# Gate weights spread over the partitions by DMA, and weighted on GpSimd

**Trace summary.** The page is one execution under the profiler, slowest core; times in us unless marked ns, Lnnn a source line. Parts: engine busy times, 40 slices in busy tenths (PEclk is TensorE's granted clock), DMA queues, the critical chain, the costliest instruction groups (busy, mean ns, idle before and its releaser), DMA issues.

```text
span 154.1 us, 4542 instructions; the slowest of 8 cores (152.8 to 154.1 us)
## 1 busy us (share of the span) xinstructions
PE 144.0 (93%) x1762; PEld 112.6 (73%) x1762; DVE 117.5 (76%) x318; ACT 97.1 (63%) x242; POOL 63.9 (41%) x88
## 2 busy tenths in 40 slices
PE   5999899999999999999998999899999999999970
PEld 4866366676577877878765776678989798999960
DVE  2777999697975877775899779717998797787663
ACT  3338699777667877855989899715449545343310
POOL 6288579799999995499011000020110000010001
PEclk9999999999999999999999999999999999999999
DMA  3011123004689007500000000000000000001001
GB/s 96 9 10 50 55 83 89 13 0 141 155 183 277 5 4 176 117 0 4 2 0 4 0 4 2 4 4 0 0 4 0 2 0 6 0 0 38 0 0 34
DMA packets 7039, 6.07 MB, mean 39 GB/s; under 512 B 739, under 2 KB 6378, under 8 KB 7018
## 3 DMA queue, kind: packets, MB, share of 16 engines
q1 hardware_dynamic: 6640, 5.64, 14.5%
q10 hardware_dynamic: 378, 0.14, 0.4%
HBM read 5.01 MB, written 0.77 MB: 38 GB/s over the span
## 4 chain that ended last, share of the span: by engine, by line
PE 56%; issue 15%; ACT 12%; DVE 11%; POOL 4%; POOLq 1%; DVEq 0%; ACTq 0%
PE T L1080 10%; PE O L1241 8%; ACT probs L991 8%; PE S L1214 6%; PE S L1205 5%; DVE neg_max L726 4%; PE T L1318 4%; PE S L1288 3%; PE S L1289 2%; PE S L1290 2%; POOL qp L510 2%; PE T L1096 2%; PE Y L1173 1%; DVE probsT L733 1%; PE Y L1089 1%
## 5 line engine op out<-in xcount | busy, mean ns | idle before, releaser
L726 DVE TENSOR_REDUCE neg_max<-S 128x1 f32<-128x512 f32 x64 | 41.1, 685 | 12.4 <-PE S L1214 11.9
L991 ACT ACTIVATE probs<-S,neg_max 128x512 f32<-128x512 f32 x64 | 43.5, 691 | 2.8 <-DVE neg_max L726 2.7
L1080 PE MATMUL T<-ident,probs 128*128 128x128 f32 x256 | 33.7, 273 | 0.9 <-ACT probsT L999 0.6
L1080 PEld LDWEIGHTS T<-ident,probs 128*128 128x128 f32 x256 | 28.6, 141 | 2.2 <-issue 0.9
L999 ACT ACTIVATE probsT<-T 128x512 f32<-128x512 f32 x35 | 20.8, 600 | 14.0 <-PE T L1080 13.6
L481 POOL TENSOR_TENSOR stats<-stats,mhalf 128x2 f32<-128x2 f32 (+1 forms) x7 | 5.2, 746 | 57.3 <-DVE stats L615 57.3
L1038 ACT ACTIVATE act<-S,late_cols 128x256 f32<-128x256 f32 x30 | 14.2, 475 | 18.4 <-PE S L1290 17.4
L1205 PE MATMUL S<-k_stack,qc 96*32 96x512 f16 (+11 forms) x320 | 20.2, 340 | 1.0 <-ACT k_stack L982 0.4
L733 DVE COPY probsT<-T 128x512 f32<-128x512 f32 x29 | 19.8, 682 | 1.0 <-PE T L1080 1.0
L1214 PE MATMUL S<-toep,qp 128*128 128x264 f16 (+23 forms) x128 | 18.5, 267 | 0.0
L843 DVE SCALAR_TENSOR_TENSOR h_sb<-S,late_cols,act 128x256 f32<-128x256 f32 x30 | 14.5, 484 | 5.2 <-PE O L1318 3.8
(11 more groups left out here) (209 smaller groups left out, 220.6 us busy)
## 6 DMA issues: line engine op xcount, KB each, us to landing
toep<-embedding_lines_dram SPq DMA_DIRECT2D x2, 192.0 KB
k_stack<-splits_dram SPq DMA_DIRECT2D x3, 128.0 KB, 2.5
q_stack<-splits_dram SPq DMA_DIRECT2D x3, 96.0 KB, 2.2
x_in<-in_L_attn_x SPq DMA_DIRECT2D x1, 256.0 KB, 3.4
splits_dram<-h_sb SPq DMA_DIRECT2D x1, 256.0 KB, 2.1
out_dram<-xn SPq DMA_DIRECT2D x2, 128.0 KB, 1.8
splits_dram<-act SPq DMA_DIRECT2D x1, 192.0 KB, 2.5
w<-in_L_ffn_sw SPq DMA_DIRECT2D x2, 64.0 KB, 3.0
```

The source lines that it names most:

```text
L726: V.tensor_reduce(neg_max[:, t:t + 1], S[t % NS][:, :], AX, ALU.max, negate=True).then_inc(s_m, 1)
L991: A.activation(probs[:, t % NE, :], S[t % NS][:, :], ACT.Exp, bias=neg_max[:, t:t + 1], accum_out=sums[:, t:t + 1]).then_inc(s_e, 1)
L1080: last = pe.transpose(bank[:, t * P:(t + 1) * P], src[:, t, :], ident[:, :])
```

**Starting point.**

| | before |
|---|---|
| time, median of 3 (us) | 155.71 (155.2 to 155.98) |
| the profiled execution's own time (us) | 155.87 |
| its span on the slowest core (us) | 154.1 (cores: 152.8 to 154.1) |
| PE busy | 144.0 us, 93% |
| DVE busy | 117.5 us, 76% |
| ACT busy | 97.1 us, 63% |
| POOL busy | 63.9 us, 41% |
| 105 to 110 us: PE, DVE, ACT, POOL busy (us) | 5.00, 4.67, 2.58, 0.70 |
| 140 to 145 us: PE, DVE, ACT, POOL busy (us) | 5.00, 3.42, 1.90, 0.00 |
| DMA, highest of the 40 slices | 277 GB/s |

**Reference program.**

```python
# x: (8, 512, 128); a sandwich of normed attention and normed experts
x = x + layernorm(attention(layernorm(x)))      # 16 heads of 8, relative positions
x = x + layernorm(ffn(layernorm(x)))

def ffn(xf):                                    # 32 experts of 64, 4 of them per token
    scores = softmax(xf @ gw + gb)
    # keep 4 of 8 groups of experts by the sum of their two best scores, then the 4 best experts
    cw = zeros(T, 32).at[arange(T)[:, None], indices].add(scores[indices])
    for e in range(32):
        h = silu(xf @ w1[e] + b1[e]) * (xf @ w3[e] + b3[e])
        y += cw[:, e:e + 1] * (h @ w2[e] + b2[e])
    z = silu(xf @ sw1 + sb1) * (xf @ sw3 + sb3) @ sw2 + sb2     # the shared expert
    return y + z
```

**Patch.** These go: the selection table that spread the weights, the split of the transposed gate weights into two float16 parts, the matmul per block and its two PSUM banks. ScalarE now copies the transposed gate weights in float32 once per half. The sync engine stores them to DRAM (32 rows of 256 values) and loads them back in five pieces of 1, 3, 4, 4 and 4 blocks, each row read by 64 partitions. GpSimd multiplies the silu by them in place (`weight_silu`); VectorE does so for the very last block alone. Six banks take inputs instead of four. The gate weights of half 0 are transposed at step 1 of the last mixing of values instead of step 7, those of half 1 at block 13 instead of 17, with the gate's steps drawn together.

```diff
@@ -71,17 +72,18 @@
           sums=37, spread=40, attn_out=44, attn=45, project=47, norms=48, normedT=54, normedT_out=54, low=55,
           logits=56, logit_max=57, gate_exp=58, gate=59)
 
-BY = dict(spread=4, weightsT0=7, divide=1, project=2, norms=2, rstd1=3, rstd2=5, normedT=8, normedT_out=8, low=8,
-          logits=9, logit_max=8, gate_exp=9, gate=9, weightsT=17,
+BY = dict(spread=4, weightsT0=1, divide=1, project=2, norms=2, rstd1=3, rstd2=5, normedT=8, normedT_out=8, low=8,
+          logits=9, logit_max=8, gate_exp=9, gate=9, weightsT=13,
           output=20, rstd3=22)
 NORM_STEPS = {2: 4, 3: 2, 4: 2, 5: 2}
-GATE_ALSO = {9: 3, 10: 2, 11: 1, 12: 1, 13: 1, 14: 2}
+GATE_ALSO = {9: 3, 10: 2, 11: 2, 12: 2}
 GATE_STEPS = {t: 1 for t in range(59, TILES + LAG)}
 EARLY = 1
 ALSO_ACT = (47, 49, 59)
 PIECES = 6
 WARM = (3, 5, 1, 1, 2, 5)
-NA13 = 4
+NA13 = 6
+CHUNKS = (0, 1, 4, 8, 12, 16)
 CW_SCALE = 4096.0
 BIAS_SCALE = 2048.0
 ABSENT, GONE = -1.0, -2.0
@@ -215,10 +214,11 @@
 
         keys_full = act1[:, 0:2, :].rearrange("p a n -> p (a n)")
         q_split = act1[:, 2:4, :].rearrange("p a n -> p (a n)").bitcast(F16).rearrange("p (k n) -> p k n", k=2)
-        k_split = h_sb[:, :, :].rearrange("p a n -> p (a n)").bitcast(F16) \
+        k_split = h_sb[:, 0:4, :].rearrange("p a n -> p (a n)").bitcast(F16) \
             .rearrange("p (s k n) -> p s k n", s=2, k=2)
 
 
+        cw_spread = probsT[:, 0, :, :].rearrange("p a b -> p (a b)").rearrange("p (k n) -> p k n", n=HN)
         scratch = probsT[:, 1, :, :].rearrange("p a b -> p (a b)")
         w_nat = scratch[:, 0:512].rearrange("p (n e) -> p n e", n=4)
         bias_rows = scratch[0:NA, 512:512 + P]
@@ -235,7 +235,7 @@
         Q_B, QS_B, QA_B, K_B, KS_B, REST_B = S[2], S[0], [S[0], S[2]], T[1], [T[0], S[1], O, Y], S[3]
         ROWS_B, REL_B, WARM_B = [O, O, Y, Y], S[1], [T[0]] * 4 + [S[2]] * 2
         XT_B = [S[3], Y]
-        A13, C, CW, YE = [S[1], S[2], S[0], O], [T[0], S[3]], [S[3], Y], [T[1], O]
+        A13, CW, YE = [S[1], S[2], S[0], T[0], S[3], O], [S[3], Y], [T[1], O]
         CW_HI, CW_ROWS = 2 * EXPERTS, 3 * EXPERTS
 
         s_x = sem("x_loaded")
@@ -323,13 +322,12 @@
         s_ge = sem("gate_exp_ready")
         s_cw = sem("gate_weights_ready")
         s_cwp = sem("gate_weightsT_in_psum")
-        s_cwt = sem("gate_weightsT_ready")
-        s_cwh = sem("gate_weightsT_high")
-        s_cwb = sem("gate_weightsT_for_biases")
+        s_cwb = sem("gate_weightsT_ready")
+        s_cws = sem("gate_weightsT_stored")
+        s_cwl = [sem(f"gate_weights_spread{q}") for q in range(len(CHUNKS) - 1)]
         s_w13 = sem("expert_weights_split")
         s_pool = sem("gpsimd_steps")
         s_ab = sem("expert_inputs_ready")
-        s_c = sem("expert_weights_spread")
         s_silu = sem("silu_ready")
         s_g = sem("silu_weighted")
         s_h = sem("hidden_ready")
@@ -337,18 +335,23 @@
         s_out = sem("out_ready")
         s_stored = sem("out_stored")
 
-        N_MASK = 18
+        N_MASK = 17
         N_TABLES = 9
         block = ctx.enter_context(nc.Block())
 
         x_v = x.rearrange("b (t p) d -> p (b t) d", p=P)
         line_store = nc.dram_tensor("embedding_lines_dram", [2, 2, DK, 2, LINE], F16, kind="Internal").ap()
         split_store = nc.dram_tensor("splits_dram", [2, P, 2, SEQ], F16, kind="Internal").ap()
+        cw_store = nc.dram_tensor("gate_weights_dram", [HALVES, EXPERTS, HN], F32, kind="Internal").ap()
         out_v = out.rearrange("b (t p) d -> p (b t) d", p=P)
 
-        def spread_blocks(m):
+        def weighted(m):
 
             return m - m // NB
+
+        def chunk_of(k):
+
+            return max(q for q in range(len(CHUNKS) - 1) if CHUNKS[q] < k)
 
         def block_of(m):
 
@@ -437,6 +440,20 @@
             sp.wait_ge(s_w13, 1)
             load_w13(sw3, w3, s_w3)
             for n in range(HALVES):
+                sp.wait_ge(s_cwb, n + 1)
+                sp.dma_start(cw_store[n, :, :], cwT[CW_HI:CW_ROWS, half(n)]).then_inc(s_cws, 16)
+                sp.wait_ge(s_cws, 16 * (n + 1))
+                if n == 0:
+                    sp.wait_ge(s_pv, HALVES + 1)
+                for q, (first, end) in enumerate(zip(CHUNKS, CHUNKS[1:])):
+                    if n:
+                        sp.wait_ge(s_cwl[q], 32 * n)
+                    for e in range(2):
+                        src = bass.AP(cw_store.tensor, (n * EXPERTS + 2 * first + e) * HN,
+                                      [[0, INTER], [2 * HN, end - first], [1, HN]])
+                        sp.dma_start(cw_spread[e * INTER:(e + 1) * INTER, n * BLOCKS + first:n * BLOCKS + end, :],
+                                     src).then_inc(s_cwl[q], 16)
+            for n in range(HALVES):
                 sp.wait_ge(s_out, n + 1)
                 sp.dma_start(out_v[:, blocks(n), :], y_tok[:, blocks(n), :]).then_inc(s_stored, 16)
             sp.wait_ge(s_stored, 16 * HALVES)
@@ -485,7 +502,6 @@
             pool.wait_ge(s_xn1, NT)
             mask(pool.memset(v_pad[:, :, :], 0.0))
             mask(pool.memset(rows[:, 0, :], 0.0))
-            mask(pool.memset(cwT_hl[CW_HI:, :], 0.0))
             mask(pool.memset(cwT[:, :], 0.0))
             mask(pool.memset(cwT[0:1, :], 1.0))
             mask(pool.memset(gt[:, :, :, :], 0.0))
@@ -564,10 +580,7 @@
             left_keys()
             content_queries(tiles_of(2))
             pool.tensor_copy(spread[:, :].rearrange("p (h d) -> p h d", d=DK),
-                             headmask[:, :].unsqueeze(2).to_broadcast([P, HEADS, DK]))
-            pool.wait_ge(s_eye, 1)
-            pool.tensor_copy(bc_sel[:, :, :], eye32[:, :].unsqueeze(2).to_broadcast([P, EXPERTS, INTER])) \
-                .then_inc(s_sel, 1)
+                             headmask[:, :].unsqueeze(2).to_broadcast([P, HEADS, DK])).then_inc(s_sel, 1)
             content_queries(tiles_of(3))
             pool.wait_ge(s_qr2, 3)
             position_queries(2, tiles_of(2))
@@ -579,10 +592,25 @@
             for n in (1, 2):
                 rstd(n, blocks(0), 1)
             reciprocals_by_query(1)
-            for n in (1, 2):
-                rstd(n, blocks(1), 2)
-            for n in range(HALVES):
-                rstd(3, blocks(n), n + 1)
+
+            def weight_silu(m):
+
+                n, k = block_of(m)
+                at = act1[:, buffer(m), :]
+                pool.wait_ge(s_silu, m + 1)
+                pool.wait_ge(s_cwl[chunk_of(k)], 32 * (n + 1))
+                pool.tensor_tensor(out=at, in0=at, in1=cw_spread[:, n * BLOCKS + k - 1, :], op=ALU.mult) \
+                    .then_inc(s_g, 1)
+
+            for m in range(HALVES * NB):
+                if block_of(m)[1] and m != LAST:
+                    weight_silu(m)
+                for n in (1, 2):
+                    if m == BY[f"rstd{n}"]:
+                        rstd(n, blocks(1), 2)
+                if m == BY["rstd3"]:
+                    rstd(3, blocks(0), 1)
+            rstd(3, blocks(1), 2)
 
         @block.vector
         def _(dve):
@@ -718,8 +746,6 @@
             V.tensor_copy(k_stack[:, 3, RIGHT, :], KS_B[3][0:STACK, :]).then_inc(s_ksv, 1)
             early_position(1)
             low_queries(1, slice(P, SEQ), REST_B[:, 0:SEQ - P])
-            V.tensor_reduce(eye32[:, :], ident[:, :].rearrange("p (g e) -> p e g", e=EXPERTS), AX,
-                            ALU.add).then_inc(s_eye, 1)
 
             def row_max(t):
                 dve.wait_ge(s_s, t + 1)
@@ -821,22 +847,18 @@
                                                   ALU.is_equal, ALU.mult)
                 last.then_inc(s_cw, 1)
 
-            def weightsT(n):
-                dve.wait_ge(s_cwh, n + 1)
-                at = slice(EXPERTS, CW_HI)
-                V.scalar_tensor_tensor(cwT_hl[at, half(n)], CW[n][at, 0:HN], CW_SCALE, cwT_hl[at, half(n)], ALU.mult,
-                                       ALU.subtract).then_inc(s_cwt, 1)
-
             def hidden(m):
 
                 k, a, last = block_of(m)[1], buffer(m), last_in(m)
-                dve.wait_ge(s_silu, m + 1)
-                if k:
-                    n = spread_blocks(m)
-                    dve.wait_ge(s_c, n)
-                    V.scalar_tensor_tensor(act1[:, a, :], C[n % 2][:, 0:HN], 1.0 / CW_SCALE, act1[:, a, :], ALU.mult,
-                                           ALU.mult).then_inc(s_g, 1)
-                    dve.wait_ge(s_g, n)
+                if k and m != LAST:
+                    dve.wait_ge(s_g, weighted(m))
+                else:
+                    dve.wait_ge(s_silu, m + 1)
+                if m == LAST:
+                    dve.wait_ge(s_cwl[chunk_of(k)], 32 * HALVES)
+                    V.tensor_tensor(act1[:, a, :], act1[:, a, :], cw_spread[:, HALVES * BLOCKS - 1, :],
+                                    ALU.mult).then_inc(s_g, 1)
+                    dve.wait_ge(s_g, weighted(m))
                 if last is not None:
                     dve.wait_ge(s_y, last + 1)
```

(28 more changed lines are left out.)

**Effect.** New time over old: 1.038, so slower.

| | before | after |
|---|---|---|
| time, median of 4 (us) | 155.45 (155.15 to 155.98) | 161.95 (160.39 to 162.44) |
| ratio | | 1.038 (1.034 to 1.042) |
| span of the slowest core in the profile (us) | 154.1 | 158.4 (cores: 154.9 to 158.4) |
| mean granted clock of TensorE by core | 0.991 to 1.000 | 0.969 to 0.994 |

The kernel became 3.8% slower; 154.4 us was forecast. One run of the four, in which one die was slower than the other, is in the median and not in the ratio.

What follows compares the result with a forecast made beforehand. TensorE was taken to set the pace in the expert blocks; -3.5 - 0.5 + 2.9 = -1.1 us gave 154.6, and an unseen overlap of gate steps made it 154.4 us, range 152.4 to 156.4.

Steps and rivals of the forecast that it cites:

- The 32 removed matmuls, 3.5 us: In the expert blocks, one TensorE start of 0.11 us goes from each of 32 weighted blocks: 3.5 us, all on the path.
- GpSimd keeps up with the multiplication: In the expert blocks, GpSimd takes VectorE's multiplication; nearest form 672 ns, well under a block of 1.1 us.
- The later pieces have more time: Gate weights loaded from DRAM after the first piece were expected to have more slack than its about 2 us.
- The store and the first load: From about 102 us, about 2.5 us each, first weights in place near 107 us, about 2 us before needed.
- The wait at block 13 for the gate of half 1: TensorE reaches the moved transposes at about 120.4 us, the gate ends near 123.3: about 2.9 us of standing.
- The table load for the exponential: In the gate of half 1, it began at 116.27 us before and was expected 0.8 us sooner.
- The wait of 0.5 us that the forecast took off: TensorE's wait before the matmul at 120.60 us was to go away, saving about 0.5 us.
- an overlap of the gate's steps: Some unseen overlap of gate steps was assumed, making 154.4 us likeliest instead of the summed 154.6.
- The way to the slower side: Spread by DMA lands 3 us later, VectorE stands at block 1, step 13 waits 3 us more: about 157.5 us; slower 0.23.

**Why the prediction was wrong.**

**The main cause.** The forecast was 154.4 us and 161.95 were measured. The gate weights now reach the partitions by way of DRAM, a store and ten loads that follow each other, and from their transposes to the products of the first block this takes 6 to 7 us, to those of the next three 9 to 10, where the spreading by a matmul took about 2. With the loads left out, so that GpSimd multiplied by old values of the same tile at the same price, the kernel took 158.34 us; with the transposes of half 1's gate weights back at block 17 besides, it took 152.49 us, below the 155.3 of before. Putting the transposes back with the loads in place took 164.52 us. So neither the late loads nor the early step is the cause alone. The loads need the gate at block 13, the gate can't be ready there, and TensorE pays on one side or the other, some 9 us together (161.95 against 152.49). Of these the early step makes 5.9 us by itself (158.34 - 152.49), and with it in place the loads add about 3.5 (161.95 against 158.34).

**The 32 removed matmuls, 3.5 us: right.** Late in half 1, where TensorE waits for nothing, a block took 1.10 us instead of 1.21. Without loads and with the transposes back at block 17 the kernel was 2.8 us faster than before with GpSimd weighting, and 3.2 us faster with VectorE weighting (152.18 against 155.36 us).

**GpSimd keeps up with the multiplication: right, but its neighbour was left out.** The form was priced at 672 ns and took 729, inside a block of 1.1 us. Not in the sum was that some of VectorE's operations in the norms and the gate, on inputs in SBUF, took more than twice as long while GpSimd weighted: a pair went from 0.61 to 1.41 us, another from 0.60 to 1.42, one of the gate from 0.28 to 0.81. With VectorE weighting in place of GpSimd the first two were back at 0.61 and 0.60, and the kernel took 159.74 us instead of 161.95, with intervals that overlap a little. VectorE's product with one input in PSUM stayed at 0.48 us. The Trainium skill ("SBUF — State Buffer", Who interferes with whom) says that a VectorE instruction with two SBUF inputs, or in a mode that uses both ports, shares an interface with GpSimd and one of them waits for the other's whole instruction; these rows agree.

**"The later pieces have more time": the step that failed first.** The store and the first load took the 5 us that were forecast and began 2 us sooner on core 4, the slowest in the profile, so block 1 was weighted there at 104.8 us instead of 107. But the piece for blocks 2 to 4 let GpSimd go only at 108.2. Its loads went out behind those of the first piece, and the last of them took 4.7 us to land where the first load of all had taken 2.5; no run changed the number or the order of the loads, so what part of this is their size and what part queueing stays open. I set each piece against TensorE's need of it, and even there the second one was 0.5 us late. Moreover VectorE, in order, stands at block 2, and behind block 2 come the norms of half 1: they began at 109.4 us instead of 106.7 on the same core. TensorE then stood 1.9 us for outputs and 1.9 us for the second norm, which the sum did not hold. The loads made the first of these and little of the other: without them TensorE stood for no output and still 1.5 us for the norm, and 0.7 us without them, with the transposes at block 17 and VectorE weighting.

**The wait at block 13 for the gate of half 1: right in kind, undersized.** The forecast put 2.9 us of standing at the transposes moved there; 3.6 were measured on core 4, with the last gate operation ending at 126.2 us instead of 123.3. The table load for the exponential, forecast 0.8 us sooner than before, came 3.0 us later than before on that core. The wait does not hang on the loads: without them it was 3.6 us on all eight cores, and moving the transposes to block 13 then cost 5.9 us of the kernel's time. The wait of 0.5 us that the forecast took off did go, but was 0.3 us of idle time in the rows, and the 0.2 us taken off for an overlap of the gate's steps had no row behind it.

**TensorE's clock: not in the sum.** On core 4 TensorE stood 3.6 us after smaller waits, and ran at a granted clock of 0.50, 1.2 GHz, until 131.5 us; this cost about 2.6 us there (half of 5.3). The clock fell on seven of the eight cores; on the eighth, which stood as long at the transposes, it was 1.00 up to 150 us, and its span still grew from 152.9 to 156.7 us. With idle matmuls put into the two waits, for the second norm and for the gate weights, the clock was at 1.00 on all cores from 110 to 145 us and the kernel took 159.84 us instead of 161.95, so the size is near 2 us, loosely. The Trainium skill ("TensorE: Matmul & The Clock Gate", HAM oscillation) tells of a matmul kernel whose TensorE waits for DMA in each step of its loop and starts again at half clock; the trace agrees on seven cores, though the last wait here was for VectorE.

**The way to the slower side.** The prediction named late loads that hold VectorE at block 1 and slip the norms and the gate, at 157.5 us. The slip came, one block later, and by 2.7 us instead of 3; but TensorE stood for it mostly at the outputs, while the wait at block 13 came out only 0.7 us over the forecast, loads or not. The price of 157.5 us was 4.5 us short, and held neither the doubled operations nor the clock.

**What to carry to other kernels.**

Before a short on-chip step is replaced by a trip through DRAM, follow what stands behind its first use on the in-order engine that waits, not only the engine that sets the pace: here the second piece came 0.5 us late for TensorE itself, and it put off the norms queued behind block 2 on VectorE by 2.7 us. Latency that must be hidden by moving a producer earlier is only hidden if the producer can be ready then; else the wait changes its place. And a wait of some microseconds on TensorE can have a second price in the clock behind it: after 3.6 us of standing at the transposes, with the loads or without, the granted clock was 0.50 on some cores and 1.00 on others, so the forecast is a range and not one number.

**What the runs showed that was not expected.**

- The move of a multiplication from VectorE to GpSimd, 31 blocks of 0.4 us, was worth nothing where TensorE sets the pace (152.49 against 152.18 us).
- Matmuls with no use in a wait of TensorE made a kernel quicker, 159.84 against 161.95 us with intervals that just touch, by holding its clock.
- The cores of one run part: in the profile after, spans went from 154.9 to 158.4 us with mean granted clocks of 0.969 to 0.994, where before all but one lay between 152.8 and 153.5.
